# Fused layernorm, gated linear attention, MLP and mixture of experts: the last hidden group of a unit split first, weight maxima and copies in pieces, and one norm output on ScalarE

## The chip, the cores and the metric

The kernel runs on one core of one Trainium2 chip. The metric is the device time of one execution in microseconds (us), the median of several runs. The kernel before takes 971.5 us (three runs, 970.17 to 978.72).

## The reference, cut to what matters

The input is 4 sequences of 1024 tokens with 256 features. Two blocks read the same normalized tokens and both are added to the input:

```python
xn  = layernorm(x)                       # no weights, eps 1e-5
out = x + attn(xn) + ffn(xn)

def attn(x):                             # 4 heads, key width 32, value width 64
    h = rms(x, attn_norm_w)
    q, k, v = h @ Wq, h @ Wk, h @ Wv
    glog = log_sigmoid(h @ Wgk1 @ Wgk2 + bgk2) / 16
    o = gla(q, k, v, glog)               # chunks of 64 tokens; S = S * exp(b_last) + kd^T v
    o = rms(o, gnorm_w) * silu(h @ Wg)
    x2 = o @ Wo + x
    n = rms(x2, mlp_norm_w)
    return x2 + (silu(n @ W_gate) * (n @ W_up)) @ W_down      # hidden width 704

def ffn(x):                              # 8 experts, each token takes 2
    n = rms(x, norm_scale)
    c, ids = top2(softmax(n @ w_router))
    # expert: (val * silu(gate)) @ w_down, width 704
    return x + sum_j c_j * expert[ids_j](n)
```

## The kernel before, in words

**Attention stage.** The 4096 tokens are 32 tiles of 128. `body` (one function of this name on each engine) works on several tiles at once: the statistics of tile i, the scaling and first products of tile i-1, the gates and keys of the next older, the linear attention behind it, and the output product and second norm of tile i-5. Eight steps stand in the program one behind another, the rest is a loop of eight steps. VectorE makes `xn` (the layernorm's output, L936) and `xr`, ScalarE and VectorE split each operand of a product into an fp16 part and the fp16 rest, and a product is three matmuls on these parts (L1281, L1282, L1283). Keys are copied by ScalarE from a bank into `ken`, a buffer that is zero outside the head's chunk, twice a tile (L698, L699); the state matmuls read it into bank 4. GpSimd takes powers (`rhp`, L511), products and the layout of the state.

**Units.** After the tiles come 56 units. A unit takes gathered or plain rows of normalized tokens through one expert: up product (256 to 2 x 704), silu and product, down product (704 to 256). The first 16 units (DU = 16) are dense ones of 256 tokens for the shared MLP, which is held as expert 0; then 31 units of two tiles and 9 of one tile for the experts 1 to 8. The step of unit i does on TensorE: the transposes of unit i, the up product of unit i-1 in three groups (n = 0, 1, 2) on two pairs of banks, and the down product of unit i-2. On ScalarE: the scaled output `yo` of unit i-3, the fp16 part `xT_h` of unit i, and for each group of unit i-1 the silu `sg` and the fp16 part `hT_h` of the group before. On VectorE: `xT_l`, the product `hid` of each group, and the rest `hT_l`. The third group is special, as 704 is 5.5 x 128: three half silus, two products, and its fp16 parts are made in the next step, after the next unit's first `sg` and `hid`.

**The experts' weights.** During the dense units the experts 1 to 8 are prepared, one in two steps. SyncE loads the fp32 weights of an expert into `stage_u` (1.4 MB) and `stage_d` (0.77 MB) with `weights(e)`, two buffers each. VectorE takes maxima of their absolute values (`amax_up`, L859 to L863, `amax_dn`), TensorE spreads each over the partitions (`spread_up`, `spread_dn`, L1378), VectorE makes the scales (`scale_up`, `scale_dn`), ScalarE writes the fp16 copy into `wall` (`hi_up`, L679; `hi_dn`, L684 and L686, where the first pass scales in place), and VectorE the rest (`lo_up`, L897; `lo_dn`, L901 and L906). In an odd step VectorE does the up maximum after group 0 and the up scale and down maximum after group 2, and ScalarE both copies of the up weights at the step's end; in the even step after it VectorE does the down scale and the rests, ScalarE the down copies.

**GpSimd in the units.** It makes the per-unit scale columns `usc` and `ysc`, adds `b_sb` or `yo` to the output in memory by DMA (L628), sends the tokens' routing pairs to `meta` by indirect DMA (L638), makes the indices `idg` (L586) from the table that SyncE reads back, and gathers the rows `xg` of a later unit (L594).

The order on every engine is that of the code; what stands between engines are semaphores. The names in a row are those of the code, and `L1448` is the first transpose of a step on TensorE.

## Time and profile before

| what | value |
|---|---|
| median of three runs | 971.5 us |
| profiled execution, its own time | 970.9 us |
| its span | 969.0 us |
| TensorE (PE) busy | 859.4 us, 89% |
| VectorE (DVE) busy | 628.3 us, 65% |
| ScalarE (ACT) busy | 540.1 us, 56% |
| GpSimd (POOL) busy | 509.8 us, 53% |
| mean granted TensorE clock | 0.97 |

The profile is one execution on the chip. Busy time is the share of the span in which an engine worked on instructions that count; weight loads of TensorE stand apart as PEld. The tiles of attention end at about 278 us, the dense units run to 507 us, the paired and single units fill the rest. A stage is read from its own windows and timelines, since a share of the span is a mean over all three.

### The profile page before, as it was taken

Reading aid. Unit: us, or ns where it says so; the run is one execution under the profiler, and the core shown is the slowest. Engines: PE = TensorE matmul, PEld = TensorE weight load, DVE = VectorE, ACT = ScalarE, POOL = GpSimd, SP = SyncE. Lnnn points to the kernel's source line nnn. Section 1 sums busy time; section 2 is a strip of 40 time slices with the busy share of each in tenths; the row PEclk is TensorE's granted clock in tenths of the full one; section 3 lists DMA queues with packets and bytes.
Section 4 is the critical chain, followed back from the end, with each engine's and each line's share of the span. In section 5 each row is a group of like instructions: output and inputs, shape, how many; then the busy total and the mean of one; then the engine's idle time right before and its main releaser. Section 6 shows DMA issues by size and latency. Waiting matters only on the chain.

```text
span 969.0 us, 27564 instructions
## 1 busy us (share of the span) xinstructions
PE 859.4 (89%) x8679; PEld 711.2 (73%) x8680; DVE 628.3 (65%) x1600; ACT 540.1 (56%) x1194; POOL 509.8 (53%) x676
## 2 busy tenths in 40 slices
PE   1779989989966778999879999999999999999995
PEld 1456667667645666888768888888888888888773
DVE  5799989989967788788886444444444444443331
ACT  1567767778745356566665545455445554544442
POOL 4357767767621046577634455555555555545332
PEclk9899999999978989999999999999999999999999
DMA  9341222215101339988942222322222222222110
GB/s 127 78 144 61 78 68 70 82 66 179 61 32 60 90 38 132 126 132 131 132 42 51 51 46 47 47 45 42 43 43 47 48 47 43 48 40 40 20 20 1
DMA packets 64129, 65.40 MB, mean 67 GB/s; under 512 B 18736, under 2 KB 59216, under 8 KB 64048
## 3 DMA queue, kind: packets, MB, share of 16 engines
q1 hardware_dynamic: 43152, 41.54, 20.4%
q0 software_dynamic: 20192, 22.05, 15.0%
q8 instruction: 44, 0.72, 0.3%
q10 hardware_dynamic: 704, 0.79, 0.3%
q14 instruction: 37, 0.30, 0.1%
HBM read 38.91 MB, written 26.35 MB: 67 GB/s over the span
## 4 chain that ended last, share of the span: by engine, by line
PE 51%; issue 18%; POOL 11%; DVE 7%; DMA 6%; ACT 3%; SPq 1%; POOLq 0%; DVEq 0%; ACTq 0%
PE bank L1281 16%; PE bank L1283 15%; PE bank L1282 15%; DMA xg<-rows 5%; POOL rhp L511 3%; PE bank L1448 2%; POOL qbd L542 2%; POOL og L521 2%; POOL xs L537 2%; DVE pm L859 2%; PE bank L1497 1%; PE bank L1496 1%; POOL b_sb L527 1%; DVE hid L1190 1%; ACT wall L679 1%
## 5 line engine op out<-in xcount | busy, mean ns | idle before, releaser
L1281 PE MATMUL bank<-xT_h,wall 128*128 128x256 f16 (+1 forms) x1232 | 329.9, 268 | 14.6 <-DVE hid L1190 12.6
L1283 PE MATMUL bank<-xT_h,wall 128*128 128x256 f16 (+1 forms) x1232 | 329.7, 268 | 0.0
L1282 PE MATMUL bank<-xT_l,wall 128*128 128x256 f16 (+1 forms) x1232 | 328.3, 267 | 0.0
L1281 PEld LDWEIGHTS bank<-xT_h,wall 128*128 (+1 forms) x1232 | 121.5, 99 | 35.6 <-DVE hid L1190 13.4
L1190 DVE SCALAR_TENSOR_TENSOR hid<-bank,usc,sg 128x512 f32<-128x512 f32 (+1 forms) x112 | 79.2, 707 | 98.5 <-PE bank L1283 94.6
L1281 PE MATMUL bank<-wall,hT_h 128*128 (+1 forms) x515 | 140.5, 273 | 1.8 <-DVE hT_h L1174 1.6
L1282 PE MATMUL bank<-wall,hT_h 128*128 (+1 forms) x515 | 140.5, 273 | 0.0
L1283 PE MATMUL bank<-wall,hT_l 128*128 (+1 forms) x515 | 140.4, 273 | 0.0
L1283 PEld LDWEIGHTS bank<-xT_h,wall 128*128 (+1 forms) x1232 | 121.5, 99 | 15.4
L1282 PEld LDWEIGHTS bank<-xT_l,wall 128*128 (+1 forms) x1232 | 122.0, 99 | 13.0
L628 POOL DMA_INDIRECT out_x<-yo,ids x71 | 114.2, 1608 | 28.8 <-issue 25.8
L806 ACT ACTIVATE sg<-bank,usc 128x512 f32<-128x512 f32 (+1 forms) x112 | 73.1, 654 | 91.5 <-PE bank L1283 86.7
L1179 DVE SCALAR_TENSOR_TENSOR xT_l<-bank,xT_h 128x512 f16<-128x512 f32 (+1 forms) x56 | 36.3, 649 | 127.2 <-ACT xT_h L796 127.0
L591 POOL COPY usc<-ext 128x2 f32 (+1 forms) x56 | 22.3, 399 | 170.3 <-DVE hid L1196 170.1
L779 ACT ACTIVATE hT_h<-hid 128x512 f16<-128x512 f32 (+1 forms) x168 | 99.2, 591 | 16.9 <-DVE hid L1190 13.1
L791 ACT ACTIVATE yo<-bank,ysc 128x256 f32<-128x256 f32 x103 | 43.5, 468 | 90.8 <-PE bank L1497 90.8
L638 POOL DMA_INDIRECT meta<-pairs,slot_i x64 | 72.4, 1130 | 28.6 <-issue 19.2
L594 POOL DMA_INDIRECT xg<-rows,idg x71 | 72.7, 1024 | 23.9 <-issue 23.9
L1170 DVE TENSOR_TENSOR hT_l<-hid,hT_h 128x512 f16<-128x512 f32 (+1 forms) x112 | 71.6, 639 | 0.0
L1193 DVE SCALAR_TENSOR_TENSOR hid<-bank,usc,sg 64x256 f32<-64x256 f32 (+1 forms) x56 | 26.3, 469 | 59.0 <-ACT sg L810 57.9
L808 ACT ACTIVATE sg<-bank,usc 64x256 f32<-64x256 f32 (+1 forms) x56 | 25.2, 451 | 68.5 <-PE bank L1283 68.3
L511 POOL TENSOR_TENSOR rhp<-rh,half 128x4 f32<-128x4 f32 x32 | 32.6, 1020 | 51.1 <-DVE rh L927 51.0
(248 smaller groups left out, 2005.0 us busy)
## 6 DMA issues: line engine op xcount, KB each, us to landing
stage_u<-in_wup SPq DMA_DIRECT2D x9, 1408.0 KB, 10.0
stage_d<-in_wdn SPq DMA_DIRECT2D x9, 512.0 KB
xin<-in_x SPq DMA_DIRECT2D x32, 128.0 KB, 2.2
rows<-xr SPq DMA_DIRECT2D x32, 128.0 KB, 1.9
rows<-n_sb SPq DMA_DIRECT2D x32, 128.0 KB, 1.7
out_x<-b_sb SPq DMA_DIRECT2D x32, 128.0 KB, 1.7
xg<-rows SPq DMA_DIRECT2D x16, 256.0 KB
out_x<-yo POOLq DMA_DIRECT2D x16, 256.0 KB, 17.5
```

What stands on the lines that cost most here:

```text
L511: g.tensor_tensor(rhp[:], rh[:], half[:], ALU.pow).then_inc(sem("rhp_ready"), 1)
L594: g.indirect_dma_start(out=xg[:, x_.q, a, :], out_offset=None, in_=rows, in_offset=bass.IndirectOffsetOnAxis(ap=idg[:, x_.q, a:a + 1], axi ...
L628: g.indirect_dma_start(out=out, out_offset=bass.IndirectOffsetOnAxis(ap=ids[:, w.q, a:a + 1], axis=0), in_=yo[:, w.q, a, :], in_offset=Non ...
L638: g.indirect_dma_start(out=meta, out_offset=bass.IndirectOffsetOnAxis(ap=slot_i[:, m_, k:k + 1], axis=0), in_=pairs[:, m_, k, :], in_offse ...
L779: s.activation(hT_h[:, m_.q, 2 * n:2 * n + 2, 0:w], hid[:, g_, 0:2 * w].rearrange("p (c n) -> p c n", c=2), ACT.Copy).then_inc(sem("hth_re ...
L791: s.activation(yo[:, y.q, a, :], bank[5 + y.q][:, a * D:(a + 1) * D], ACT.Copy, scale=ysc[:, y.q, a:a + 1]).then_inc(sem("y_ready"), 1)
L806: s.activation(sg[:, g_, 0:2 * w], gb[:, 0:2 * w], ACT.Silu, scale=usc[:, m_.q, 0:1]).then_inc(sem("sg_ready"), 1)
L1170: v.tensor_tensor(hT_l[:, m_.q, 2 * n:2 * n + 2, 0:w], hid[:, g_, 0:2 * w].rearrange("p (c n) -> p c n", c=2), hT_h[:, m_.q, 2 * n:2 * n + ...
L1190: v.scalar_tensor_tensor(hid[:, g_, 0:2 * w], vb[:, 0:2 * w], usc[:, m_.q, 1:2], sg[:, g_, 0:2 * w], ALU.mult, ALU.mult).then_inc(sem("h_r ...
L1281: m.matmul(outp, hi, whi, start=first, stop=False, skip_group_check=True)
L1282: m.matmul(outp, hi, wlo, start=False, stop=False, skip_group_check=True)
L1283: return m.matmul(outp, lo, whi, start=False, stop=last, skip_group_check=True)
```

## The change

**Before the tiles.** The scaling of the rows of `Wo` by the head norm's weight was two instructions ahead of the maxima of the weights. It is now one, behind the weight scale, and takes in `ew3[:, 1:2]`, the factor which `gs` no longer carries (`gs` becomes a plain product).

**Attention tiles.** `xn` is made by ScalarE (an Identity activation with scale `sd` and bias `nmr` = -mean x rstd; VectorE makes the column `nmr`). `ken` is one copy; the state matmuls contract the 64 rows of the chunk, and the second chunk's go to bank 3, so `at` waits for them too.

**Units.** The order is new for the fp16 parts of the last group, which come at the start of the step after, ahead of `yo` and `xT_h` on ScalarE and of `xT_l` on VectorE. The third gate chunk of the last group goes to the `vb` bank, which joins the two last `hid` products to one, and the last silu waits for that bank. Dense units read their scales from `ext`, without `usc` and `ysc`. The preparation of an expert is: SyncE loads the up weights in an even step and the down weights in the next odd step; in the odd step VectorE takes the up maximum in two pieces (groups 0 and 1) and the down maximum after group 2; in the even step TensorE spreads both maxima at once, VectorE makes both scales, ScalarE copies the up weights in two pieces (groups 1 and 2), VectorE makes their rests there; in the next odd step ScalarE copies the down weights in one pass (group 0) and VectorE makes their rests (group 2).

The diff, cut:

```diff
+                weights_up(e)
+                weights_dn(e)
+
+            def weights_up(e):
+
                 s_ = e % 2
                 if e >= 2:
                     sp.wait_ge(sem("up_lo"), 2 * (e - 2) + 2)
+                sp.dma_start(stage_u[s_][:], wup[e].rearrange("k p n -> p k n")).then_inc(sem(f"stage_u_in{s_}"), 16)
+
+            def weights_dn(e):
+
+                s_ = e % 2
+                if e >= 2:
                     dn_free(sp, e - 2)
-                sp.dma_start(stage_u[s_][:], wup[e].rearrange("k p n -> p k n")).then_inc(sem(f"stage_u_in{s_}"), 16)
...
                 if r % 2 == 0:
-                    weights(r // 2 + 1)
+                    weights_up(r // 2 + 1)
+                elif r // 2 + 1 <= E:
+                    weights_dn(r // 2 + 1)
...
-                s.activation(st_, st_, ACT.Copy, scale=fd[:]).then_inc(sem("dn_fit"), 1)
-                act.wait_ge(sem("dn_fit"), e + 1)
-                s.activation(part(e, DNH, KH * D), st_, ACT.Copy).then_inc(sem("dn_hi"), 1)
+                s.activation(part(e, DNH, KH * D), st_, ACT.Copy, scale=fd[:]).then_inc(sem("dn_hi"), 1)
...
                     wait(act, sem("m_done"), b.i - 1)
-                    s.activation(ken[0:CH, bp, 0, :], bank[4][0:CH, P:2 * P], ACT.Copy).then_inc(sem("ken_ready"), 1)
-                    s.activation(ken[CH:P, bp, 1, :], bank[4][CH:P, P:2 * P], ACT.Copy).then_inc(sem("ken_ready"), 1)
+                    s.activation(ken[:, bp, :], bank[4][:, P:2 * P], ACT.Copy).then_inc(sem("ken_ready"), 1)
...
                 if 0 <= i - 1 < NT:
+                    act.wait_ge(sem("nmr_ready"), l.i + 1)
+                    wait(act, sem("x2_ready"), l.i - U + 1)
+                    wait(act, sem("xs_ready"), l.i - U + 1)
+                    s.activation(xn[:, l.q, :], xin[:, l.q, :], ACT.Identity, scale=sd[:, lp, 0:1], bias=nmr[:, lp:lp + 1]).then_inc(sem("xn_ready"), 1)
...
+                if 0 <= i - 2 < NU:
+                    high(u.back(2), 2, i - 2)
                 if 0 <= i - 3 < NU:
 
...
-                            s.activation(sg[HT:P, g_, 0:w], gb[0:HT, w:2 * w], ACT.Silu, scale=usc[0:HT, m_.q, 0:1]).then_inc(sem("sg_ready"), 1)
+                            s.activation(sg[HT:P, g_, w:2 * w], gb[0:HT, 0:w], ACT.Silu, scale=gs_[0:HT]).then_inc(sem("sg_ready"), 1)
+                            s.activation(sg[0:HT, g_, 0:w], gb[HT:P, 0:w], ACT.Silu, scale=gs_[HT:P]).then_inc(sem("sg_ready"), 1)
+                            act.wait_ge(sem("v_done"), m_.i * 3 + (n + 1))
+                            s.activation(sg[HT:P, g_, 0:w], bank[2 + 2 * g_][0:HT, w:2 * w], ACT.Silu, scale=gs_[0:HT]).then_inc(sem("sg_ready"), 1)
...
-                        elif i >= 2:
-                            high(m_.back(1), 2, i - 2)
-                        if i == 4 and n == 0:
-                            act.wait_ge(sem("wo_done"), NT)
-                            hi_up(2, 0)
-                            hi_up(2, 1)
-                        if n == 1 and i % 2 == 0 and 4 <= i <= DU:
+                        if i == 1 and n == 1:
+                            hi_dn(1)
+                        if i % 2 == 0 and 4 <= i <= DU:
+                            if i == 4 and n == 0:
+                                act.wait_ge(sem("wo_done"), NT)
+                            if i == 8 and n == 0:
+                                phase1_done(act)
+                                act.wait_ge(sem("slots_ready"), 2)
+                                act.wait_ge(sem("etab_ready"), 1)
+                            if n > 0:
+                                hi_up(h, n - 1)
+                        if i % 2 == 1 and 5 <= i <= DU + 1 and n == 0:
                             hi_dn(h)
...
-                        hi_up(h + 1, 0)
-                        hi_up(h + 1, 1)
...
-            def amax_up(e, n):
-                dve.wait_ge(sem(f"stage_u_in{e % 2}"), (e // 2 + 1) * 16)
-                v.tensor_reduce(pm[:], stage_u[e % 2][:], AX, ALU.max, apply_absolute_value=True).then_inc(sem("pm_steps"), 1)
...
+            def amax_up(e, n, ks=(0, 1)):
+                for k in ks:
+                    dve.wait_ge(sem(f"stage_u_in{e % 2}"), (e // 2 + 1) * 16)
+                    v.tensor_reduce(pm[:, k:k + 1], stage_u[e % 2][:, k, :], AX, ALU.max, apply_absolute_value=True).then_inc(sem("pm_steps"), 1)
...
-                v.tensor_tensor(part(e, DNL, KF * D), stage_d[e % 2][:, 0:KF, :].rearrange("p c n -> p (c n)"), part(e, DNH, KF * D), ALU.subtract).then_inc(sem("dn_lo0" if e == 0 else "dn_lo"), 1)
...
+                v.scalar_tensor_tensor(part(e, DNL, KF * D), stage_d[e % 2][:, 0:KF, :].rearrange("p c n -> p (c n)"), fd[:], part(e, DNH, KF * D),
+                                       ALU.mult, ALU.subtract).then_inc(sem("dn_lo0" if e == 0 else "dn_lo"), 1)
+                v.scalar_tensor_tensor(part(e, DNL + KF * D, D, HT), stage_d[e % 2][HT:P, KF, :], fd[HT:P, :], part(e, DNH + KF * D, D, HT),
+                                       ALU.mult, ALU.subtract).then_inc(sem("tail_lo"), 1)
...
-                    wait(dve, sem("x2_ready"), l.i - U + 1)
-                    wait(dve, sem("xs_ready"), l.i - U + 1)
-                    v.tensor_scalar(xn[:, l.q, :], xin[:, l.q, :], mv[:, lp, 0:1], sd[:, lp, 0:1], ALU.subtract, ALU.mult).then_inc(sem("xn_ready"), 1)
+                    wait(dve, sem("xn_ready"), l.i - 1)
+                    v.tensor_scalar(nmr[:, lp:lp + 1], mv[:, lp, 0:1], sd[:, lp, 0:1], -1.0, ALU.mult, ALU.mult).then_inc(sem("nmr_ready"), 1)
...
-                    v.scalar_tensor_tensor(gs[:, bp, :], bank[2][:, DV:2 * DV], ew3[:, 1:2], sig[:], ALU.mult, ALU.mult).then_inc(sem("gs_ready"), 1)
+                    v.tensor_tensor(gs[:, bp, :], bank[2][:, DV:2 * DV], sig[:], ALU.mult).then_inc(sem("gs_ready"), 1)
...
-                    dve.wait_ge(sem("a_done"), b.i + 1)
+                    dve.wait_ge(sem("m_done"), b.i + 1)
                     wait(dve, sem("o_done"), b.i)
...
-            for k in range(KD):
-                v.tensor_scalar(w1r[:, k, CO:NC1], w1r[:, k, CO:NC1], gnw_sb[:], None, ALU.mult).then_inc(sem("wo_scaled"), 1)
...
+            v.tensor_scalar(w1r[:, :, CO:NC1], w1r[:, :, CO:NC1], gnw_sb[:], ew3[:, 1:2], ALU.mult, ALU.mult).then_inc(sem("wo_scaled"), 1)
...
-                A, B = i % 2 == 1 and 5 <= i < DU, i % 2 == 0 and 6 <= i <= DU
+                A, B = i % 2 == 1 and 5 <= i < DU, i % 2 == 0 and 4 <= i <= DU
...
+                if 0 <= i - 2 < NU:
+                    low(u.back(2), 2, i - 2)
...
-                        if n < 2:
-                            dve.wait_ge(sem("v_done"), m_.i * 3 + (n + 1))
-                            v.scalar_tensor_tensor(hid[:, g_, 0:2 * w], vb[:, 0:2 * w], usc[:, m_.q, 1:2], sg[:, g_, 0:2 * w],
-                                                   ALU.mult, ALU.mult).then_inc(sem("h_ready"), 1)
-                        else:
-                            v.scalar_tensor_tensor(hid[HT:P, g_, w:2 * w], gb[HT:P, w:2 * w], usc[HT:P, m_.q, 1:2], sg[HT:P, g_, w:2 * w],
-                                                   ALU.mult, ALU.mult).then_inc(sem("h_ready"), 1)
-                            dve.wait_ge(sem("v_done"), m_.i * 3 + (n + 1))
-                            v.scalar_tensor_tensor(hid[:, g_, 0:w], vb[:, 0:w], usc[:, m_.q, 1:2], sg[:, g_, 0:w],
-                                                   ALU.mult, ALU.mult).then_inc(sem("h_ready"), 1)
+                        dve.wait_ge(sem("v_done"), m_.i * 3 + (n + 1))
+                        vs = usc[:, m_.q, 1:2] if i - 1 >= DU else ext[:, 1, 0:1]
+                        v.scalar_tensor_tensor(hid[:, g_, 0:2 * w], vb[:, 0:2 * w], vs, sg[:, g_, 0:2 * w],
+                                               ALU.mult, ALU.mult).then_inc(sem("h_ready"), 1)
                         if n > 0:
                             low(m_, n - 1, i - 1)
-                        elif i >= 2:
-                            low(m_.back(1), 2, i - 2)
-                        if A and n == 0:
-                            amax_up(h + 1, 1)
+                        if A and n < 2:
+                            amax_up(h + 1, 1, (n,))
                         if A and n == 2:
-                            scale_up(h + 1, fnw_sb, 7)
                             amax_dn(h + 1)
+                        if n == 2 and i % 2 == 1 and 5 <= i <= DU + 1:
+                            lo_dn(h)
                         if B and n == 0:
...
-                            scale_dn(h)
-                            lo_up(h, 0)
-                        if B and n == 1:
-                            lo_up(h, 1)
-                        if B and n == 2:
-                            lo_dn(h)
+                            dve.wait_ge(sem("all_dn"), h + 1)
+                            scale_up(h, fnw_sb, 7)
+                            scale_dn(h, 7, P)
+                        if B and n > 0:
+                            lo_up(h, n - 1)
...
+                    pe.wait_ge(sem("ken_ready"), b.i + 1)
+                    pe.wait_ge(sem("v_ready"), b.i + 1)
...
-                    pe.wait_ge(sem("ken_ready"), 2 * b.i + 2)
-                    pe.wait_ge(sem("v_ready"), b.i + 1)
+                    mb = [bank[4][:, 0:dv], bank[3][:, NH * CH:NH * CH + dv]]
                     for c_ in range(2):
+                        t_ = slice(c_ * CH, (c_ + 1) * CH)
                         for n in range(NH):
-                            ins = m.matmul(bank[4][n * dk:(n + 1) * dk, c_ * dv:(c_ + 1) * dv], ken[:, bp, c_, n * dk:(n + 1) * dk],
-                                           v_sb[:, bp, n * dv:(n + 1) * dv], start=True, stop=True)
+                            ins = m.matmul(mb[c_][n * dk:(n + 1) * dk], ken[t_, bp, n * dk:(n + 1) * dk],
+                                           v_sb[t_, bp, n * dv:(n + 1) * dv], start=True, stop=True)
...
-                            chunk(gb[:, 0:w], GCOL[4])
-                            chunk(gb[:, w:2 * w], GCOL[5]).then_inc(sem("g_done"), 1)
+                            chunk(gb[:, 0:w], GCOL[4]).then_inc(sem("g_done"), 1)
+                            chunk(vb[:, w:2 * w], GCOL[5])
                             chunk(vb[:, 0:w], VCOL[4]).then_inc(sem("v_done"), 1)
...
-                            spread_both(2, bank[7])
-                        if n == 0 and i % 2 == 0 and 6 <= i <= DU:
-                            spread_dn(h)
-                    if i % 2 == 1 and 5 <= i < DU:
-                        spread_up(h + 1)
+                        if n == 0 and i % 2 == 0 and 4 <= i <= DU:
+                            if i == 4:
+                                pe.wait_ge(sem("x2_ready"), NT)
+                            pe.wait_ge(sem("am_up"), h)
+                            pe.wait_ge(sem("am_dn"), h)
+                            spread_both(h, bank[7])
```

On VectorE, in the odd steps of the dense units (here with the preparation of expert 3; `pm`, `pmn`, `pr` are the maxima), the rows before are:

```order
L1179 SCALAR_TENSOR_TENSOR xT_l<-bank,xT_h 128x512
L1190 SCALAR_TENSOR_TENSOR hid<-bank,usc,sg 128x512
L1173 TENSOR_TENSOR hT_l<-hid,hT_h 128x256
L1174 TENSOR_TENSOR hT_h<-hid,hT_h 64x256
L859 TENSOR_REDUCE pm<-stage_u 128x2
L861 TENSOR_TENSOR pmn<-pm,nabs 128x2
L863 TENSOR_REDUCE pr<-pmn 128x1
L1190 SCALAR_TENSOR_TENSOR hid<-bank,usc,sg 128x512
L1170 TENSOR_TENSOR hT_l<-hid,hT_h 128x512
L1193 SCALAR_TENSOR_TENSOR hid<-bank,usc,sg 64x256
L1196 SCALAR_TENSOR_TENSOR hid<-bank,usc,sg 128x256
L1170 TENSOR_TENSOR hT_l<-hid,hT_h 128x512
```

and now:

```order
L1191 TENSOR_TENSOR hT_l<-hid,hT_h 128x256
L1192 TENSOR_TENSOR hT_h<-hid,hT_h 64x256
L1199 SCALAR_TENSOR_TENSOR xT_l<-bank,xT_h 128x512
L1210 SCALAR_TENSOR_TENSOR hid<-bank,ext,sg 128x512
L879 TENSOR_REDUCE pm<-stage_u 128x1
L1210 SCALAR_TENSOR_TENSOR hid<-bank,ext,sg 128x512
L1188 TENSOR_TENSOR hT_l<-hid,hT_h 128x512
L879 TENSOR_REDUCE pm<-stage_u 128x1
L882 TENSOR_TENSOR pmn<-pm,nabs 128x2
L884 TENSOR_REDUCE pr<-pmn 128x1
L1210 SCALAR_TENSOR_TENSOR hid<-bank,ext,sg 128x512
L1188 TENSOR_TENSOR hT_l<-hid,hT_h 128x512
```

The parts of the last group (`128x256`, `64x256`) went ahead of `xT_l`, the maximum became two pieces behind the first and the second `hid`, and the last `hid` is one of 128x512.

On ScalarE, from the end of the step in which the up weights are copied (`wall<-stage_u`) into the next, before:

```order
L808 ACTIVATE sg<-bank,usc 64x256
L809 ACTIVATE sg<-bank,usc 64x256
L810 ACTIVATE sg<-bank,usc 64x256
L779 ACTIVATE hT_h<-hid 128x512
L679 ACTIVATE wall<-stage_u_159,fu 128x1408 x2
L791 ACTIVATE yo<-bank,ysc 128x256 x2
L796 ACTIVATE xT_h<-bank 128x512
L806 ACTIVATE sg<-bank,usc 128x512
L779 ACTIVATE hT_h<-hid 128x512
```

and now:

```order
L834 ACTIVATE sg<-bank,ext 64x256
L835 ACTIVATE sg<-bank,ext 64x256
L837 ACTIVATE sg<-bank,ext 64x256
L795 ACTIVATE hT_h<-hid 128x512
L694 ACTIVATE wall<-stage_u,fu 128x1408
L795 ACTIVATE hT_h<-hid 128x512
L812 ACTIVATE yo<-bank,ext 128x256 x2
L818 ACTIVATE xT_h<-bank 128x512
L832 ACTIVATE sg<-bank,ext 128x512
L699 ACTIVATE wall<-stage_d,fd 128x1536
```

The copies of `stage_u` stood together ahead of `yo` and `xT_h`; now they stand behind the second and the third group of a step, the part `hT_h` of the last group stands between them and `yo`, and the copy of `stage_d` behind the next step's first silu.

## Rows read from the trace of the kernel before

**Rows 1.** Timeline of DVE, attention stage: start us, us, engine, line, operation [idle before]:
```profile
108.98 0.16 DVE L927 TENSOR_SCALAR rh<-ss 128x4 f32<-128x4 f32 x1
...
109.50 0.41 DVE L936 TENSOR_SCALAR xn<-xin,mv,sd 128x256 f32<-128x256 f32 x1
...
110.56 0.41 DVE L951 TENSOR_TENSOR og<-bank,rhp 128x256 f32<-128x256 f32 x1
...
116.09 0.16 DVE L927 TENSOR_SCALAR rh<-ss 128x4 f32<-128x4 f32 x1
```

**Rows 2.** Windows: length, busy PE, PEld, DVE, ACT, POOL (instructions), clock, DMA share, GB/s:
```profile
147.00:193.00 46.00, 44.45 (x613) 32.29 (x613) 44.95 (x169) 36.41 (x112) 34.31 (x45) 1.00 0.24 80
388.36:506.73 118.37, 107.72 (x955) 94.66 (x955) 98.12 (x171) 76.79 (x117) 70.12 (x76) 0.99 0.84 113
```

**Rows 3.** Timeline of POOL, same attention tile:
```profile
109.22 1.02 POOL L511 TENSOR_TENSOR rhp<-rh,half 128x4 f32<-128x4 f32 x1 [0.31 <-DVE rh L927]
```

**Rows 4.** Timeline of PE, same attention tile:
```profile
112.55 0.33 PE L1351 MATMUL bank<-ident,og 128*128 128x128 f32 x1 [0.30 <-POOL og L521]
```

**Rows 5.** Timeline of PE, dense steps and two paired steps:
```profile
341.25 0.55 PE L1378 MATMUL bank<-ident,pr 128*128 128x128 f32 x1 [7.86 <-DVE pr L867]
...
363.52 0.28 PE L1281 MATMUL bank<-xT_h,wall 128*128 128x256 f16 x1 [4.88 <-DVE hid L1190]
...
371.84 0.27 PE L1448 MATMUL bank<-ident,xg 128*128 128x128 f32 x1
...
388.36 0.47 PE L1448 MATMUL bank<-ident,xg 128*128 128x128 f32 x1 [3.89 <-DMA xg<-rows]
...
478.10 0.27 PE L1448 MATMUL bank<-ident,xg 128*128 128x128 f32 x1
...
506.73 0.33 PE L1448 MATMUL bank<-ident,xg 128*128 128x128 f32 x1 [3.60 <-DMA xg<-rows,idg]
...
520.02 0.27 PE L1448 MATMUL bank<-ident,xg 128*128 128x128 f32 x1
...
531.38 0.27 PE L1448 MATMUL bank<-ident,xg 128*128 128x128 f32 x1
```

**Rows 6.** Timeline of DVE, two late dense steps:
```profile
431.02 0.69 DVE L1179 SCALAR_TENSOR_TENSOR xT_l<-bank,xT_h 128x512 f16<-128x512 f32 x1 [2.39 <-ACT xT_h L796]
...
435.71 0.75 DVE L1190 SCALAR_TENSOR_TENSOR hid<-bank,usc,sg 128x512 f32<-128x512 f32 x1
...
438.79 0.49 DVE L1193 SCALAR_TENSOR_TENSOR hid<-bank,usc,sg 64x256 f32<-64x256 f32 x1
...
440.31 1.49 DVE L901 TENSOR_TENSOR wall<-stage_d,wall 128x1280 f16<-128x1280 f32 x1
...
443.55 0.42 DVE L1173 TENSOR_TENSOR hT_l<-hid,hT_h 128x256 f16<-128x256 f32 x1
...
444.45 3.09 DVE L859 TENSOR_REDUCE pm<-stage_u 128x2 f32<-128x2816 f32 x1
...
455.87 0.69 DVE L1179 SCALAR_TENSOR_TENSOR xT_l<-bank,xT_h 128x512 f16<-128x512 f32 x1 [2.39 <-ACT xT_h L796]
```

**Rows 7.** Timeline of ACT, dense stage:
```profile
291.16 1.28 ACT L806 ACT_TABLE_LOAD   x1
...
426.95 1.47 ACT L679 ACTIVATE wall<-stage_u,fu 128x1408 f16<-128x1408 f32 x1 [2.51 <-DVE fu L879]
```

**Rows 8.** Timeline of ACT, attention tile:
```profile
107.78 0.50 ACT L749 ACTIVATE n_sb<-x,r 128x256 f32<-128x256 f32 x1
...
112.29 0.47 ACT L723 ACTIVATE v_sb<-bank,ew 128x256 f32<-128x256 f32 x1 [0.76 <-PE bank L1283]
```

**Rows 9.** Timeline of POOL, end of dense stage and end of program:
```profile
481.57 0.18 POOL L619 COPY ysc<-ext 128x2 f32<-128x2 f32 x1 [4.50 <-ACT yo L791]
...
501.73 0.19 POOL L586 COPY idg<-meta_sb 128x2 int32<-128x2 int32 x1 [12.86 <-DMA meta_sb<-meta]
...
962.30 1.58 POOL L628 DMA_INDIRECT out_x<-yo,ids  x1 [3.05 <-DMA out_x<-yo,ids]
```

108 lines of the change are left out of this document (41 added, 67 removed).

## Prediction

> **What bounds the kernel now.** I read the windows by stage and the timelines of single engines in one repeating piece of each, then the rows in which TensorE stood idle; the question is each time which wait ends last.
>
> The program has three stretches. The attention part repeats one tile every 7.11 us: the op `rh` starts at 108.98 and again at 116.09 [rows 1]. Over 46 us of it VectorE is busy 44.95 and TensorE 44.45 [rows 2], so neither has room, and a ring closes the period: `rh` on VectorE, the power `rhp` on GpSimd (109.22 to 110.24 [rows 3]), the product `og` (first half, L951) on VectorE at 110.56, the second `og` product on GpSimd, the transpose on TensorE, which stood 0.30 us for it [rows 4], then ScalarE, VectorE and `rh` again. Of this ring only one place is queueing: `rhp` ends at 110.24, its reader starts at 110.56, because VectorE is still at `xn` and its followers.
>
> The paired stage after 506.73 has a step of 11.36 us (520.02 to 531.38) with TensorE never idle [rows 5]. I call that the pace of TensorE.
>
> The dense stage lies between. In it each step should also take 11.36, but from 388.36 to 506.73 nine steps take 118.37 us, 13.2 each [rows 2, 5]. VectorE shows why: two steps last from 431.02 to 455.87, 24.85 us, and its only idle time in them is 2.39, waiting for ScalarE's `xT_h` [rows 6]. So 22.46 us of VectorE work plus that stall set the pair, against 22.72 for TensorE. The stall hangs on this: both copies of an expert's up weights stand on ScalarE in one piece ahead of `yo` and `xT_h`, and wait themselves 2.51 for `fu` [rows 7]. Earlier the same stage has long holes of TensorE: 7.86 at 341.25 and 4.88 at 363.52, both for VectorE, one like them before, and 3.89 at 388.36 for a load of `xg` [rows 5].
>
> **The change part by part.** The sum is made against the profiled execution's 970.9 us, 0.6 below the median of 971.5.
>
> *Before the tiles.* The two scalings of `Wo`'s rows, each of the size and form of `xn` (0.41 [rows 1], less where they overlap), leave VectorE's path ahead of the weight scale; one wider instruction comes back after `fw`, where ScalarE copies `w1h` anyway. I take 0.5 off, with 0 and 0.8 as ends.
>
> *Attention tiles.* VectorE loses `xn` (0.41 long, and that is nearly its slot) and one pointer operand of `gs`; it gains the column `nmr`, about 0.15 by the length of `rh` [rows 1]. That is 0.3 less queue ahead of `og`, but `og` cannot start before `rhp` ends at 110.24, so the ring gains 110.56 less 110.31, 0.25 us. The ends are 0 (another link closes) and 0.45 (all of `xn`). ScalarE gets the activation for `xn`: `n_sb`, the same size with one pointer, takes 0.50 [rows 8]; even 0.65 minus the second `ken` copy fits the 0.76 in which ScalarE waits ahead of `v_sb` [rows 8]. If that cover were gone `xh` would be late by 0.4, and with it TensorE. The Trainium skill ("ScalarE: Activation LUTs", What ACT_TABLE_LOAD costs) gives each pointer operand 93 ns and would make this op 0.59 by estimate; it changes nothing in the sum. `at` now waits for all matmuls of the state update too; by TensorE's order these end just before `at` comes up. Some 22 tiles at the full period give 5.5. In the first tiles ScalarE also loses one of two passes over the down weights, worth 0 to 1.5; I take 0.5. Together with the 0.5 above: **6.5 us**.
>
> *Early dense steps.* The hole at 341.25 and the one before it stay: what VectorE does ahead of them (the routing arithmetic, the maxima of expert 2) is the same list, with one product per unit instead of two (two of about 0.49 become one of 0.75, 0.23 less [rows 6]) but two low parts of the last group (0.42 each, the row at 443.55 is one [rows 6]) now stand ahead of the first product. The hole at 363.52 shrinks: the low down weights of expert 2 (the larger piece 1.49 [rows 6], with the small one 1.9) leave the list ahead of it, products are joined, low parts added, and it comes 2.5 earlier, with 0.8 and 4 as ends (the second if TensorE also keeps its full clock there). From there to the next step TensorE also waited for the spread of the up maxima; that one is now in the next step with the other. By that the step at 371.84 starts 4.4 earlier. The step after it (388.36) had 16.52 for its predecessor; at 11.36 plus 0.4 for a late product plus 1.5 for `xg`, 13.2, it gains 3.3 more. **7.7 us** in all, ends 3 and 13.
>
> *Later dense steps.* First VectorE: 22.46 less 0.5 for two joined products plus 0.1 for a maximum in two pieces (3.09 in one [rows 6]) and 0.05 for the low parts with a multiplication, 22.1. I laid the new order against TensorE's pace. In an odd step a half maximum (1.55) fits between two products; the odd step's tail (down maximum, low down weights) runs 3.0 into the even step; there the first product ends 5.2 after the step's start and TensorE needs it at 5.7; the even step ends 1.5 over and the lag is gone by the next product. ScalarE does one weight copy behind each group, and none stands ahead of `xT_h`. So the pair goes at TensorE's pace with half a microsecond to spare. The loads: SyncE now issues 1.4 MB, then `xg`, then 0.77 MB a step later, where all 2.2 MB stood ahead of the `xg` that TensorE waited for; behind SyncE's new wait for the down stage only the next `xg` is queued, 19 us ahead of its reader. I take 11.5 a step, 103.5 for nine. The last of them cannot start at will: GpSimd sends the last routing scatters only after `yo` (481.57, 3.47 after the step at 478.10), reads the table back at 501.73, gathers, and TensorE starts at 506.73, 28.6 after 478.10 [rows 5, 9]. Without ScalarE's block `yo` is 3.0 earlier and this chain is 25.6; two steps are 23.0, so 2.6 of waiting stays, where the row has 3.60. 118.4 less 106.1 makes **12.3 us**, ends 0 (a pair stays at 24.85) and 16.
>
> *After it.* The last expert's low weights now come in steps 16 and 17 and hold TensorE about 0.8 and 0.4: 1.2 given back, at most 3. In the paired stage TensorE has no idle time to give. At the end the last down product starts over 1 us earlier, but the last scatter (962.30) waits for the one before [rows 9]: nothing.
>
> Sum: 6.5 + 7.7 + 12.3 - 1.2 = 25.3; 970.9 - 25.3 = 945.6, and with the median's 0.6 **946 us**.
>
> **The rivals.**
> 1. *Forecast, 0.55*: 946, own range 939 to 953.
> 2. *The late dense steps find another bound, 0.27.* The transfer engines are busy 0.84 of the nine steps [rows 2], and VectorE's reserve per pair is 0.6. If a pair takes 24 instead of 23, four and a half pairs cost 4.5 more, and `xg` rows late by 1 to 4 us, as the 3.89 of [rows 5], come on top: 950 to 962, I say 956. For it: 0.84 in 118 us would be 0.93 in 106. Against: the single batch of 2.2 MB is split.
> 3. *The attention ring does not shorten, 0.12.* TensorE's hole there is only 0.30, and the state matmuls or `xn` through ScalarE may take up the 0.25: 952.
> 4. *The last group ahead of the first product stalls every double step, 0.04.* ScalarE's high part and VectorE's low parts of the last group (0.85) now precede the first product, and TensorE's third group waits for that product. If it came over 1.5 late in the 40 steps at TensorE's pace, each 0.7 of excess costs 28 and the kernel ends slower, about 975; it decides from 0.65 a step. Against it: VectorE idles there.
> 5. *The activation for `xn` swaps tables, 0.02.* The one swap in the trace costs 1.28 [rows 7]; two in each of 32 tiles are 82, so 1027. Against it, the instruction list of ScalarE shows no added load. No row shows this function; the Trainium skill ("ScalarE: Activation LUTs", Table sets: the hidden batching unit) says identity sits in every set, and by it this rival falls.
>
> **Chances.** 1 per cent is about what a measurement of this kernel tells from no change. Faster by more than that (below 961.8): cases 1, 3 and nearly all of 2, 0.92. Within it: 0.05. Slower: 0.03. The range 935 to 962 takes in the ends of cases 1 to 3: below, 946 less 4 for the attention tiles, 3.5 for the dense pace and 3 for the early holes; above, rival 2's end.
>
> **What would show it.** `rh` to `rh` at 6.9 instead of 7.11, TensorE's hole before the `og` transpose gone or at 0.1; the hole at 341 still there, that at 363 half as long; TensorE without a wait for the up maxima in odd steps; nine steps from the seventh in 104 to 108; the first gathered step still waiting 2 to 3; 11.4 a step after it as before. Wrong would be: steps of 12 and more in the late dense stage (then rival 2, and whether `xg` or a product is waited for says which half), or a period of 7.1 in attention (rival 3).

## The result, and the profile after

The changed kernel takes 961.4 us (four runs, 958.54 to 963.8) against 972.8 of the kernel before (four runs): the ratio is 0.986, with an interval of 0.984 to 0.989. It is faster by 1.4%, where 946 us, 2.6%, was forecast. The profiled execution took 961.37 us. The page of the profile after, its head and the busy time of three engines:

```profile
span 959.3 us, 27461 instructions
...
PE 855.1 (89%) x8679; PEld 710.6 (74%) x8680; DVE 613.1 (64%) x1552; ACT 536.4 (56%) x1185; POOL 503.7 (53%) x643
```

The span is 9.7 us shorter. By stretches, with the starts of the dense steps on TensorE (the first transpose of each) and the forecast beside them:

| stretch | before | after | gained | forecast |
|---|---|---|---|---|
| start to VectorE's first operation on the weights | 9.98 | 12.78 | -2.8 | 0 |
| from there to the first dense step | 267.9 | 260.9 | 7.0 | 6.5 |
| dense steps 0 to 6 | 110.5 | 101.4 | 9.1 | 7.7 |
| steps 7 to 13 | 89.7 | 89.3 | 0.4 | 9.2 |
| steps 14 and 15 | 28.6 | 31.1 | -2.5 | 3.0 |
| from step 16 to the end | 462.3 | 463.8 | -1.6 | -1.2 |

(The forecast of 12.3 for the nine steps is given in its two parts here: seven steps at 11.5, and the chain of 25.6 for two.) The stretches came within 0.5 us of the forecast or better, but for the start and the nine late dense steps, 7 to 15; these nine are 14.4 us short.

The windows of the changed kernel; the columns are those of [rows 2]. The second is the seven steps, the third the two steps of the chain:

```profile
147.00:193.00 46.00, 45.09 (x612) 32.44 (x612) 44.45 (x175) 38.48 (x116) 36.56 (x48) 1.00 0.23 74
375.04:464.34 89.30, 83.94 (x743) 74.33 (x742) 74.52 (x125) 55.11 (x87) 59.66 (x51) 0.96 1.03 125
464.34:495.46 31.12, 25.68 (x214) 21.51 (x212) 24.74 (x41) 16.67 (x27) 9.19 (x9) 0.95 0.76 87
```

In the seven steps TensorE is busy for all but 5.4 us; the share of the transfer engines (next to last) is 1.03, where the kernel before had 0.88 in the same seven steps. Over all nine it is 0.96, against the 0.84 of [rows 2]. What TensorE waited for in the nine steps (waits of 375.04 to 495.47; sum, times, longest):

```profile
PE bank L1440 <- DMA xg<-rows: 6.4, 2, 4.3
PE bank L1440 <- DMA xg<-rows,idg: 3.0, 1, 3.0
PE bank L1440 <- issue: 1.1, 1, 1.1
```

No wait for VectorE or ScalarE is left. The waits for `pr` (the up maximum), which five steps of the kernel before had, are gone:

```profile
PE bank L1378 <- DVE pr L863: 5.1, 5, 1.4
```

That line is the kernel before's, over its nine steps. Loads of `xg` stand in their place. On the timeline of TensorE:

```profile
402.67 0.48 PE L1440 MATMUL bank<-ident,xg 128*128 128x128 f32 x1 [4.31 <-DMA xg<-rows]
...
452.93 0.33 PE L1440 MATMUL bank<-ident,xg 128*128 128x128 f32 x1 [1.06 <-issue]
...
479.19 0.33 PE L1440 MATMUL bank<-ident,xg 128*128 128x128 f32 x1 [2.09 <-DMA xg<-rows]
...
495.46 0.33 PE L1440 MATMUL bank<-ident,xg 128*128 128x128 f32 x1 [3.04 <-DMA xg<-rows,idg]
```

An additional price stands behind the first of them: the step from 402.67 to 416.76 has no hole and takes 14.09 at a granted clock of 0.80, where the odd steps at full clock take 11.35. So the seven steps are 45.4 (four odd ones at 11.35) and 35.4 (three even ones at 11.80), 80.8, plus 5.4 of waiting and 2.7 of lower clock, 88.9 of the 89.3.

The rows that came 4.31 us late were not issued late. SyncE issued them right behind the up weights of one expert:

```profile
376.06 0.37 SPq L384 DMA_DIRECT2D stage_u<-in_wup  x1
376.48 0.47 SPq L432 DMA_DIRECT2D xg<-rows  x1
```

TensorE was ready for them at 398.36, 22 us later, and had them at 402.67.

The two steps before the sixteenth are a chain of transfers. GpSimd's last routing scatter, SyncE's read of the table, and the indices, after; and, for the kernel before, the scatter and the read that [rows 9] do not hold:

```profile
471.37 0.97 POOL L653 DMA_INDIRECT meta<-pairs,slot_i  x1 [0.30 <-issue]
...
483.17 0.37 SPq L472 DMA_DIRECT2D meta_sb<-meta  x1
...
490.34 0.19 POOL L603 COPY idg<-meta_sb 128x2 int32<-128x2 int32 x1 [18.00 <-DMA meta_sb<-meta]
```

```profile
487.90 0.97 POOL L638 DMA_INDIRECT meta<-pairs,slot_i  x1 [0.30 <-issue]
...
494.57 0.37 SPq L451 DMA_DIRECT2D meta_sb<-meta  x1
```

SyncE reads once all scatters have landed. From the end of the last issue to the read it is 10.8 us after (472.34 to 483.17), 5.7 before (488.87 to 494.57). Counted from the fourteenth step the last scatter is issued 2.8 earlier (7.0 behind its start, not 9.8), the landing takes 5.1 longer, the rest is the same: 28.6 - 2.8 + 5.1 makes 30.9 of the measured 31.1. The landing is not the same from run to run: in the three later profiles of the changed kernel it took 11.2, 8.5 and 5.5 us, and the two steps 32.2, 29.6 and 25.5, so once they came at the forecast of 25.6.

### The profile page after: what moved, and what is told of

Its sections match the earlier page's. It is cut to its first block, busy times and chain, and to the rows that moved or that the text cites. A ratio compares the mean times of both kernels' runs of the same rounds, so it can differ in the third digit from the quotient of the medians.

```text
span 959.3 us, 27461 instructions
## 1 busy us (share of the span) xinstructions
PE 855.1 (89%) x8679; PEld 710.6 (74%) x8680; DVE 613.1 (64%) x1552; ACT 536.4 (56%) x1185; POOL 503.7 (53%) x643
## 4 chain that ended last, share of the span: by engine, by line
PE 56%; issue 18%; POOL 12%; DVE 6%; DMA 4%; ACT 2%; POOLq 0%; SPq 0%; DVEq 0%; ACTq 0%
PE bank L1284 18%; PE bank L1286 16%; PE bank L1285 16%; POOL rhp L531 3%; DMA xg<-rows 3%; PE bank L1440 2%; POOL qbd L563 2%; POOL og L541 2%; POOL xs L558 2%; PE bank L1488 1%; PE bank L1487 1%; POOL b_sb L547 1%; DVE hid L1210 1%; DVE wall L918 1%; DVE pm L879 1%
## 5 line engine op out<-in xcount | busy, mean ns | idle before, releaser
L1210 DVE SCALAR_TENSOR_TENSOR hid<-bank,usc,sg 128x512 f32<-128x512 f32 (+1 forms) x120 | 82.9, 691 | 162.0 <-PE bank L1286 115.5
L1284 PEld LDWEIGHTS bank<-xT_h,wall 128*128 (+1 forms) x1232 | 121.6, 99 | 32.6 <-DVE hid L1210 11.4
L795 ACT ACTIVATE hT_h<-hid 128x512 f16<-128x512 f32 (+1 forms) x168 | 99.4, 592 | 28.0 <-DVE hid L1210 26.7
L832 ACT ACTIVATE sg<-bank,usc 128x512 f32<-128x512 f32 (+1 forms) x80 | 51.2, 639 | 90.0 <-PE bank L1286 87.7
L611 POOL DMA_INDIRECT xg<-rows,idg x71 | 76.1, 1072 | 24.9 <-issue 24.0
L608 POOL COPY usc<-ext 128x2 f32 x40 | 16.0, 401 | 136.6 <-DVE hid L1210 136.3
L812 ACT ACTIVATE yo<-bank,ysc 128x256 f32<-128x256 f32 x71 | 30.3, 471 | 66.8 <-PE bank L1488 66.8
L1284 PEld LDWEIGHTS bank<-wall,hT_h 128*128 128x128 f16 x515 | 50.6, 98 | 8.2 <-issue 1.5
L1286 PEld LDWEIGHTS bank<-wall,hT_l 128*128 128x128 f16 x515 | 50.6, 98 | 6.4 <-issue 0.7
```

Of the source, the lines that this page charges most:

```text
L611: g.indirect_dma_start(out=xg[:, x_.q, a, :], out_offset=None, in_=rows, in_offset=bass.IndirectOffsetOnAxis(ap=idg[:, x_.q, a:a + 1], axi ...
L795: s.activation(hT_h[:, m_.q, 2 * n:2 * n + 2, 0:w], hid[:, g_, 0:2 * w].rearrange("p (c n) -> p c n", c=2), ACT.Copy).then_inc(sem("hth_re ...
L832: s.activation(sg[:, g_, 0:2 * w], gb[:, 0:2 * w], ACT.Silu, scale=gs_).then_inc(sem("sg_ready"), 1)
L1210: v.scalar_tensor_tensor(hid[:, g_, 0:2 * w], vb[:, 0:2 * w], vs, sg[:, g_, 0:2 * w], ALU.mult, ALU.mult).then_inc(sem("h_ready"), 1)
L1284: m.matmul(outp, hi, whi, start=first, stop=False, skip_group_check=True)
L1286: return m.matmul(outp, lo, whi, start=False, stop=last, skip_group_check=True)
```

## The experiments

Times are compared with the kernel before beside them, on the same chip: from job to job that kernel took 977 to 989 us, more than it took at first, while kernels with little crowding of transfers kept their steps. So profiles are read by stretches. "Nine steps" are 7 to 15, counted from step 0, from the start of step 7 to the start of step 16. The kernel before was profiled with its steps in the first job alone, so a comparison of steps with it goes across jobs.

**Small weight loads, in both kernels (e1).**

```diff
-    sp.dma_start(stage_u[s_][:], wup[e]...)
+    c_ = NUP if e < 4 else 64
+    sp.dma_start(stage_u[s_][:, :, 0:c_], wup[e]...[:, :, 0:c_])
-    sp.dma_start(stage_d[s_][:, 0:KF - 1, :], wdn[e, 0:(KF - 1) * P, :]...)
+    k_ = KF - 1 if e < 4 else 1
+    sp.dma_start(stage_d[s_][:, 0:k_, :], wdn[e, 0:k_ * P, :]...)
```

> The changed kernel, but the weight loads of experts 4 to 8 bring only a small piece (64 of 1408 columns up, one of five blocks down), so what is computed with them is not the reference's. Nine steps from the seventh to the sixteenth took 120.4 us in the changed kernel, where 106.1 were forecast. Theory (the loads hold the stage: the rows xg stand behind 1.4 MB in SyncE's queue and come late): TensorE's waits for xg of 4.31, 1.06 and 2.09 us go, and the lower clock after two of them (2.3 and 1.5) with them; the nine steps take 105 to 109 and the kernel 946 to 951. Rival (the lists of VectorE or ScalarE hold the new order as well): the nine steps stay above 114 and the kernel above 955.

> The kernel before, with the same small loads for experts 4 to 8. Theory (before, the lists of VectorE and ScalarE held a pair of steps at 24.8 us, so the reordering took away a real bound, and the loads lay just under it): only the waits for xg go (3.89 ahead of the seventh step, 1.80 ahead of the thirteenth), a pair stays at 24.5 to 25, nine steps take 113 to 116 of 118.4, and the kernel 963 to 968. Rival (the loads held the kernel before too): pairs at 23, nine steps below 110, kernel below 962.

The changed kernel took 950.6 us, the kernel before 967.9, where the whole kernel before took 986.7 beside them. Their nine steps, changed and before:

```profile
375.18:485.15 109.97, 104.30 (x955) 93.58 (x953) 99.60 (x166) 71.40 (x114) 68.43 (x60) 0.99 0.61 61
```

```profile
386.34:503.47 117.13, 107.34 (x956) 94.72 (x954) 101.91 (x177) 77.75 (x120) 74.77 (x80) 0.99 0.52 54
```

All seven steps of the changed kernel then run at 11.35 and 11.80 but one, and the rows `xg` of dense units are never waited for; only the chain is left (4.8 us of waiting, 28.2 from step 14 to step 16). In the kernel before, pairs of steps stay at 24.1 to 25.1 (the first of them is 27.0), and TensorE waits 5.4 us for maxima and 2.7 for the chain: whole loads account for little of its 118.4. Both forecasts of the nine steps were missed by about 1 us (110.0 for 105 to 109, 117.1 for 113 to 116), and neither rival came. So the reordering did take the old bound away, and whole loads take 7 us or more of it back in the changed kernel, whose nine steps took 117.3 to 125.5 in its four profiles.

**Smaller additions to the output (e3).**

```diff
-    g.dma_start(out[...], yo[:, w.q], accum_op=ALU.add)
+    c_ = 64 if 3 <= i - 3 < 13 else D
+    g.dma_start(out[...][:, :, 0:c_], yo[:, w.q, :, 0:c_], accum_op=ALU.add)
```

> The changed kernel, but the additions of the dense units 3 to 12 to the output move 64 of 256 columns, so the output misses part of the MLP. Theory of the whole volume (GpSimd's additions and SyncE's loads share the transfer engines; their time rose from 0.177 to 0.303 of the stage): loads go faster, most of the waits for xg go, kernel 948 to 954. Rival (SyncE's queue alone, volume and order of its own transfers): the waits stay within 2 us of 7.5 in all, kernel 957 to 962.

968.0 us (ratio 0.981, 0.980 to 0.983), and 118.9 for the nine steps, with waits for `xg` of 5.1, 3.7 and some smaller ones. The time is above both cases, but the kernel before took 986.7 in this job, so it does not compare with 961.4; the waits decide, and they did not shrink. SyncE's queue took as much of the transfer engines as in the changed kernel (queue, packets, MB, share):

```profile
q1 hardware_dynamic: 15803, 11.15, 68.9%
```

A quarter of the bytes in as many packets helped the loads nothing.

**The changed kernel again, another queue for xg, swapped loads, and earlier scatters.** One chip, four kernels.

```diff
 # e4: on ScalarE behind xT_h of unit i, for units 8 to 15; not on SyncE
+    s.dma_start(xg[:, q], rows[...unit i + 2...]).then_inc(sem(f"x_den{q}"), 16)
 # e5: SyncE
-    if r % 2 == 0:
+    if r % 2 == 1:
         weights_up(r // 2 + 1)
-    elif r // 2 + 1 <= E:
-        weights_dn(r // 2 + 1)
+    elif r >= 8:
+        weights_dn(r // 2)
+ weights_dn(E)
 # e6: e5, and GpSimd
-    if 4 <= i < DU - 1:              # three tiles a step
+    if 4 <= i <= 12:                 # four tiles for i < 9, then three
```

> The changed kernel again, beside the three below on one chip. Both theories expect the ratio of before, 0.984 to 0.989, and the same picture: TensorE waits for xg 6 to 15 us in the dense steps 7 to 16.

> The changed kernel with all its transfers, but the rows xg of the dense units 8 to 15 are loaded through ScalarE's DMA queue, issued behind xT_h, and not through SyncE's. With small weight loads the nine steps took 110.0 us, with the whole ones 120.4. Theory of the queue (xg is late because it stands behind a batch of weights in one queue): TensorE's waits for xg go, the nine steps take 108 to 112, and the kernel is 8 to 12 us faster than the changed one beside it. Rival (the transfer engines as a whole are the bound in this stretch): xg or the additions come late all the same, waits of 4 us or more remain, and the kernel is within 3 us of the changed one.

> The changed kernel, but SyncE issues the load of the next dense unit's rows ahead of each batch of weights that waits for a buffer, where the batch stood ahead of it: xg of the odd unit, then the up weights, xg of the even unit, then the down weights. Volume and queue are the same. Theory of the queue: each xg has a free step ahead of it, it lands within 12 us, the waits for xg go but for those behind a batch that is slow, and the kernel is 6 to 11 us faster than the changed one beside it. Rival (volume): the wait moves to the maxima, which then stand idle for stage_u or stage_d; the kernel is within 3 us.

> The kernel of the run before (loads swapped), and GpSimd sends the routing scatters in nine steps (four tiles in each of the first five, then three) and not in eleven, so the table is complete two steps earlier. With small weight loads the sixteenth step still waited 4.83 us for the chain scatters, table, gather, 28.2 us from the fourteenth step on. Theory (this chain is a bound of its own): the wait ahead of the sixteenth step and the lower clock behind it go, 3 to 7 us more than the swap alone. Rival (more scatters in a step delay the additions and the loads, whose engines they share): no more than 1 us, or slower than the swap alone.

| kernel | time | ratio to before (interval) | nine steps | largest waits in them |
|---|---|---|---|---|
| changed | 961.4 | 0.985 (0.983 to 0.988) | 117.3 | `xg` 0.9, 1.6, 1.0, 2.2, chain 4.8 |
| xg by ScalarE's queue | 958.9 | 0.981 (0.978 to 0.984) | 118.6 | maxima 1.7 and 0.6, chain 7.6 |
| loads swapped | 957.4 | 0.981 (0.978 to 0.984) | 115.2 | maximum 1.3, chain 7.1 |
| swapped, scatters in nine steps | 954.7 | 0.980 (0.975 to 0.986) | 113.2 | down maximum 5.9 |

TensorE's waits in the kernel with swapped loads:

```profile
PE bank L1441 <- DMA xg<-rows,idg: 7.1, 1, 7.1
PE bank L1285 <- DVE hid L1211: 1.6, 2, 0.9
PE bank L1383 <- DVE pr L889: 1.3, 1, 1.3
```

Both ways of getting `xg` past the weights do what the theory of the queue said of the rows, no step waits for them, and not what it said of the time: 2.5 and 4.0 us, not 6 to 12. The wait moves on, to the weights (VectorE stands 2.39 us for `stage_d` ahead of its maximum at 413.16 in the swapped kernel) and to the landing of the last scatters. With earlier scatters the chain is no bound, step 16 waits for nothing, and the hole comes back in step 8, where VectorE waits 7.79 for `stage_d`. The Trainium skill ("DMA: Bandwidth & Descriptors", Issuing engines are not separate DMA queues) says that transfers of all issuing engines interleave on the same 16 transfer engines, and a second issuer saves only the time of the issue. For the kernel's time the runs agree (2.5 us, and the nine steps 118.6 against 117.3); for the rows that had stood behind a batch they differ, their waits went.

**xn back on VectorE; the split of the loads alone; later scatters; half of the scatters.**

```diff
 # e7: the changed kernel
-    s.activation(xn[...], xin[...], ACT.Identity, scale=sd..., bias=nmr...)
-    v.tensor_scalar(nmr[...], mv[...], sd[...], -1.0, ALU.mult, ALU.mult)
+    v.tensor_scalar(xn[...], xin[...], mv[...], sd[...], ALU.subtract, ALU.mult)
 # e8: the kernel before
     if r % 2 == 0:
-        weights(r // 2 + 1)
+        weights(r // 2 + 1, dn=False)
+    elif r // 2 + 1 <= E:
+        weights(r // 2 + 1, up=False)
 # e9: e5, and four tiles of scatters a step in the last five of nine steps, not the first
 # e10: the changed kernel
-    for k in range(TOPK):
+    for k in range(1):
-    sp.wait_ge(sem("meta_out"), 16 * NT * TOPK)
+    sp.wait_ge(sem("meta_out"), 16 * NT)
```

> The changed kernel with xn made by VectorE as before (ken, the state matmuls, gs and all of the units stay changed). The period from rh to rh fell from 7.12 to 6.85 us. Theory (xn stood ahead of the product og in the ring): the period goes back to 7.05 to 7.12 and the kernel is 5 to 6 us slower than the changed one. Rival (ken, one copy less on ScalarE, or the state matmuls shortened the ring): the period stays at 6.85 to 6.95 and the kernel within 2 us of the changed one.

The period is 7.05 to 7.06 us. So `xn` is 0.21 of the 0.27 by which the ring shortened, and the rest of the attention edits 0.06. The stretch from the first operation on the weights to the first dense step took 269.1 us; it is 267.9 to 270.3 in four profiles with the order before and 260.1 to 262.8 in the four of the changed kernel. The time (978.9, ratio 0.989, 0.982 to 0.996) does not bear on it, since its nine steps took 131.6 us, with waits for `xg` of 6.0 and 4.3 among others.

> The kernel before, with the one edit to the loads alone: SyncE issues the up weights of an expert after an even dense unit's rows and the down weights after the next odd one's, as the changed kernel does. VectorE's and ScalarE's lists stay the old ones, with pairs of steps of 24.8 us. Theory (the split puts the rows of every dense unit behind a batch and the last down weights beside the last scatters): the scatters' landing (from the end of the last issue to the read of the table, 5.7 us before, 10.8 changed) becomes 8 to 12, waits for xg rise by 1 to 4 in the nine steps, kernel 2 to 8 us slower than the kernel before. Rival (what crowds the transfers is only that the same volume comes in less time): with the old pace the split costs nothing, kernel within 2 us of the kernel before.

Both cases missed: 974.7 us beside 988.1, ratio 0.986 (0.978 to 0.994), so the split alone makes the old order faster, in this job by as large a share as the whole change did in the first (0.986). Where the 13 us went can't be read, as the kernel before has no profile from this job. The last scatters landed in 4.4 us, and dense step 6 took 12.2 us (16.5 in the profile of before). Waits for `xg` of 1.5 and 4.2 did appear, and the nine steps took 123.9. The split is not what lengthened the landing.

> The kernel with swapped loads, and GpSimd sends the routing scatters of three tiles in each of four steps and then of four in each of five, so the table is complete two steps earlier. With four tiles in the first five steps the chain ahead of the sixteenth step was gone, but the down weights of expert 4 came 7.8 us late. Theory (the early steps are crowded, the later ones have room): no wait at the sixteenth step and none of 5.9 us in the eighth; the nine steps take 106 to 110, kernel 2 to 6 us faster than with four tiles first, 948 to 953 by that chip. Rival (the crowding only moves): a hole of 3 us or more in the steps 8 to 12, kernel 953 to 957.

The rival: a hole of 6.0 us in step 10, again for the down maximum, 964.8 us (ratio 0.978, 0.971 to 0.985). Moving the scatters moves the hole.

> The changed kernel with the routing scatter of each token's first expert alone (32 in place of 64), so the output lacks the second expert's part. Adding less to the output per packet had not helped (it was slower by 6 us). Theory (the scatters, packets of 8 bytes, are what slows the loads beside them): the waits for xg in the nine steps fall below 2 us in all, the landing of the last scatters to 6 to 8 us, the nine steps take 107 to 112. Rival (volume of SyncE's loads): waits for xg stay at 4 to 8 us, nine steps 115 to 120.

945.2 us (ratio 0.956, 0.949 to 0.962). The nine steps:

```profile
374.15:478.13 103.98, 103.98 (x954) 93.68 (x952) 96.01 (x162) 70.68 (x112) 37.41 (x35) 1.00 0.61 130
```

TensorE is busy for 103.98 of 103.98 us at full clock; chain and steps are both at their floor (the scatters land in 4.4, and steps 14 and 15 take 11.80 and 11.37). The transfers in that window: by queue, packets, MB, share of 16 engines, first of the changed kernel in its nine steps, then of this one.

```profile
q1 hardware_dynamic: 15842, 11.20, 65.3%
q0 software_dynamic: 4023, 2.51, 30.3%
...
stage_u<-in_wup SPq DMA_DIRECT2D x4, 1408.0 KB, 15.2
```

```profile
q1 hardware_dynamic: 15440, 10.84, 40.9%
q0 software_dynamic: 3099, 2.48, 18.9%
...
stage_u<-in_wup SPq DMA_DIRECT2D x4, 1408.0 KB, 7.2
```

SyncE's queue q1 moves as much in as many packets. They take 42.5 us of engine time (0.409 x 104) where they took 78.6 (0.653 x 120.4), and an up batch lands in 7.2 us in the median, not 15.2. What was taken out is 25 of the 48 scatters in the window, each of 128 rows of 8 bytes, next to no bytes. The chip is not the reason: e7, with nearly the changed kernel's lists and all scatters, ran on the same one, and its queue q1 in the nine steps (131.6 us) took 86.7.

```profile
q1 hardware_dynamic: 16177, 11.52, 65.9%
```

So the loads are slow because of the scatters beside them. Whether it is their writes or GpSimd's issuing of them, about 1 us each, is not separated, as the edit takes out both. The Trainium skill ("DMA: Bandwidth & Descriptors", Specifications) asks for transfers of at least 512 bytes for full rate, below which the engine reads, modifies and writes. The trace does not show that step: it does not list the rows of 8 bytes one by one (halving took 924 packets off queue q0, for 3200 rows). That the time of the transfers beside them nearly doubles is what these rows show.

In the kernel before SyncE's transfers were as slow, 77.2 us of engine time in its nine steps (0.652 x 118.4):

```profile
q1 hardware_dynamic: 15424, 10.82, 65.2%
q0 software_dynamic: 3792, 2.42, 17.7%
...
stage_u<-in_wup SPq DMA_DIRECT2D x4, 1408.0 KB, 10.7
```

From there to the changed kernel it is GpSimd's queue q0 that took more, 21.0 and 36.5 us.

**Half of the scatters in the kernel before, and three versions on one chip.** The edit of e11 is that of e10; e12, e13 and e14 are the changed kernel, e6 and e5 again. All four ran on one chip, beside the kernel before.

> The kernel before with the routing scatter of each token's first expert alone (32 in place of 64), so the output lacks the second expert's part. With the same cut the changed kernel took 945.2 us and its nine steps 104.0, no step waiting. Theory (the forecast had the work on the engines right, and only the transfers, crowded by the scatters, took the gain back): the lists still hold a pair at 24.8, the nine steps take 111 to 115, the kernel 962 to 968, so 17 to 23 us above the changed kernel with the same cut. Rival (the scatters cost the kernel before as much, and the reordering of the dense steps is worth little with or without them): the nine steps below 108 and the kernel below 958.

```profile
385.93:498.89 112.96, 105.51 (x956) 93.99 (x955) 100.07 (x177) 74.88 (x118) 49.73 (x54) 1.00 0.63 120
```

That is its window, and these are TensorE's waits in it:

```profile
PE bank L1378 <- DVE pr L863: 7.5, 5, 1.9
```

and its SyncE queue, with the landing of the up weights:

```profile
q1 hardware_dynamic: 15424, 10.82, 45.5%
...
stage_u<-in_wup SPq DMA_DIRECT2D x4, 1408.0 KB, 6.5
```

The numbers of the theory held: pairs of 24.8, 113.0 for the nine steps, 963.0 us (ratio 0.975, 0.972 to 0.978), and TensorE's only waits are the five for the up maximum. With the same edit the changed kernel's steps are 9.0 us shorter and its span 16.6 (944.4 against 961.0, from two chips). But the first half of the rival came too: beside 987.8 for the kernel before, halving the scatters is worth 24.9 us to the old order. The same edit takes 25.0 us off the changed kernel (970.2 in this job, e12 below, and 945.2 on the other chip). So the change gains 17.6 us with all scatters and 17.7 with half of them (962.96 against 945.23); in kernel time the scatters cost both orders about as much.

> The changed kernel beside the other three on one chip. Both theories expect a ratio of 0.98 to 0.99 to the kernel before; the transfers differ from chip to chip, so its nine steps may take 115 to 130 us.

> Swapped loads and scatters in nine steps with four tiles in the first five, once more, beside the changed kernel. It was 6.7 us below it by medians of four. Theory (the chain ahead of the sixteenth step is a bound of its own, and the rows go ahead of the weights): 3 to 9 us faster than the changed kernel. Rival (the crowding moves with the scatters): within 3 us of it.

> Swapped loads alone, once more. It was 4.0 us below the changed kernel by medians of four. Theory (position in the queue is a part of the loss): 2 to 7 us faster than the changed kernel. Rival (the loads are slow by the scatters beside them, and their order does not matter): within 2 us of it.

970.2 us (ratio 0.981, 0.978 to 0.985) for the changed kernel, 967.2 (0.980, 0.976 to 0.984) with swap and earlier scatters, 967.4 (0.978, 0.975 to 0.982) with the swap alone. Both are 3 us better, as they were 6.7 and 4.0 better on the other chip. Each of these differences lies within its intervals, so none is shown. Position in the queue is at most a small part of the loss.

**The preset of the routing table, later (e15; e16 adds the swapped loads, e17 is the changed kernel beside them).** The changed kernel's first operation on the weights started between 10.2 and 14.05 us in the profiles with its start, and at 9.75 to 9.98 in the four with the old one.

```diff
-    g.dma_start(meta..., padm[:]).then_inc(sem("meta_set"), 16)     # at the start
     for i in range(2 * U):
         body(i // U, i % U, i)
+        if i == 5:
+            g.dma_start(meta..., padm[:]).then_inc(sem("meta_set"), 16)
```

> The changed kernel, but GpSimd issues the preset of the routing table (71 KB in packets of 8 bytes) after its sixth tile and not at the program's start. VectorE's first operation on the weights waits for the last of the small loads; it started at 9.75 to 9.98 us in four profiles of the order before, and at 10.2 to 14.05 in twelve of the changed one, where one memset less stands ahead of that preset. Theory (the preset's packets crowd the first loads): the first operation starts at 9 us or earlier, the kernel is 1.5 to 4 us faster than the changed one. Rival (something else delays those loads): it starts at 10 to 12 as before, the kernel within 1 us.

> The late preset and the swapped loads together. Theory: the two gains add, 4 to 9 us faster than the changed kernel beside it. Rival (both are within what the transfers vary from run to run): within 3 us of it.

> The changed kernel as the comparison for the two above on one chip. Both theories expect a ratio of 0.98 to 0.99 to the kernel before.

The changed kernel took 966.7 us (ratio 0.979, 0.974 to 0.983), with the later preset 981.0 (0.993, 0.990 to 0.996), and 979.1 with the swap too. The step about the start held in part: the first operation came at 9.67 (10.00 with the swap too), not 10.64; that is the level of the order before, and not the 9 or earlier that was expected. The kernel as a whole went the other way, by 14.3 us, and 10.1 of them are there by the first dense step (282.67 against 272.62). VectorE in the tiles beside the preset, issued at 60.9:

```profile
73.56 0.17 DVE L947 TENSOR_SCALAR rh<-ss 128x4 f32<-128x4 f32 x1
...
88.69 0.62 DVE L943 TENSOR_SCALAR xr<-xin,mv,sd 128x256 f32<-128x256 f32 x1 [8.38 <-POOL sd L552]
89.23 1.00 DVE L947 TENSOR_SCALAR rh<-ss 128x4 f32<-128x4 f32 x1
```

One tile took 15.67 us in place of 6.85. GpSimd stood 10.28 us for the write `out_x<-b_sb`, VectorE behind it, and rows `xr` landed in 15.9 us in the median, where they take 2.3 in the same stretch of the changed kernel. The preset itself took 25.7, about as long as at the start (26.7 in the changed kernel's first profile). Small writes next to tiles that need their transfers soon are worse than at the start.

## Why the prediction was wrong where it was

*Attention tiles: right.* 7.0 us for 6.5. The period is 6.85 for 6.9. `rhp` and `og` in the changed kernel (GpSimd and VectorE), and `xn` on ScalarE:

```profile
108.88 1.02 POOL L531 TENSOR_TENSOR rhp<-rh,half 128x4 f32<-128x4 f32 x1 [0.30 <-DVE rh L946]
```

```profile
109.93 0.42 DVE L970 TENSOR_TENSOR og<-bank,rhp 128x256 f32<-128x256 f32 x1
```

```profile
110.69 0.59 ACT L730 ACTIVATE xn<-xin,nmr,sd 128x256 f32<-128x256 f32 x1
```

`og` starts 0.03 behind the end of `rhp`, where [rows 1, 3] had 0.32 between them; that was the queueing to be taken out. TensorE has no hole ahead of the transpose of `og` at 111.95. `xn` is 0.59, as estimated from the figure of the Trainium skill ("ScalarE: Activation LUTs", What ACT_TABLE_LOAD costs), against 0.65 allowed. Rival 3 fell, and so did rival 5: no tile is 2.6 us longer. The start, which the prediction costed at nothing beyond `Wo`, lost 2.8 in this profile. One memset less stands ahead of the preset of the table, which is issued at 2.79 us and not at 3.25. With the preset moved away (e15, e16) the first operation came at 9.67 and 10.00, below every profile with the changed start (10.2 to 14.05): the loss goes with the preset at that place. How it holds the small loads up is open.

*Early dense steps: the sum was right, in part by luck*, 9.1 for 7.7, within 3 to 13. The step at 371.84 came 4.4 earlier relative to the tiles' end, as forecast (363.24, after 4.2 of gain before the stage), but by other parts. The hole at 363.52 fell from 4.88 to 3.21 us, 1.7 and not 2.5, and is not half as long; the one at 341.25, which was to stay, fell from 7.86 to 6.73. The step behind it gained 4.7 where 3.3 were put (16.52 to 11.80). That gain does not come from the engines' lists: with the old lists the step took 12.2 with split loads (e8), 12.5 with small ones and 11.6 with half of the scatters (e11).

*Later dense steps: the step that failed.* "So the pair goes at TensorE's pace with half a microsecond to spare" held for the engines: with half of the scatters the pair takes 23.15, and no engine is waited for. What failed is the next one, the loads: it weighed what stands in SyncE's queue and took each transfer's duration as given, and it put 11.5 a step with no wait for `xg`. The late rows were issued 22 us ahead of their reader, more than the 19 that it allowed for the next ones, and still came late. The changed kernel waits 5.4 and pays 2.7 by the clock, 8.1 of the 8.8 us. The second term that failed is the chain: it took the yo gain (3.0, measured 2.4) and left the scatters' landing as it was, which rose from 5.7 to 10.8 in this profile (5.5 to 11.2 in the others). Both go when half of the scatters go: that gives 104.0, 2 us below the forecast of 106.1. For the chain the loads matter less: with small ones (e1) the landing was still 7.8.

A third part of the 12.3 was mis-sized on the other side. Part of what the kernel before lost in the nine steps (1.79 us for `xg`, the chain's wait) was from the same crowding; with half of the scatters it takes 113.0, not 118.4. So the pure reordering is worth 9.0 in the nine steps (113.0 against 104.0), not 12.3.

Without the crowding the whole forecast is too high as well. With half of the scatters in both kernels the spans differ by 16.6 us, where 25.3 were forecast: -1.4 at the start, 8.3 in attention, 4.9 in the dense steps 0 to 6 (7.7 forecast, for the 3.3 of step 6 went with the scatters), 9.0 in the nine, and -4.2 from step 16 on.

How much the scatters took of the gain depends on the job. The table of the result compares one profile of each kernel. By kernel times the change was worth 11.4 us in the first job and 15.6, 17.6 and 22.7 in the three later ones, because the kernel before was slower there (977.0, 987.8 and 989.4 against 961.4, 970.2 and 966.7), and in e11's job it gained as much with all scatters as with half. That the scatters make the loads late, in both orders, is shown; that they take more from the new order is shown for the nine steps of these profiles (16.4 against 5.4 us), not for the kernel's time.

*Rival 2* (0.27) is what came: `xg` late, here at 402.67, 452.93 and 479.19, and 961.4 at the upper end of its 950 to 962. It had the waits at 1 to 4 us on top of a slower pair; its mechanism, a share of 0.93 that fills up, was too mild: about the same volume took more engine time (0.96 x 120.4 is 115.6 us for 13.9 MB, where 0.84 x 118.4 was 99.4 for 13.4), nearly all of it on GpSimd's queue. The product was not waited for, so the slower pair that this rival also had did not come. *Rival 4* fell: a double step at full pace takes 11.35 us in both, so the last group's new place costs it nothing. The give-back, 1.6 for 1.2 here, was nearer 3 in most profiles: from step 16 to the end the later ones of the changed kernel took 464.9 to 465.5 us, those of the order before 461.3 to 462.5.

Left open: why the same 64 scatters cost a kernel more on one chip or run than another (the nine steps of the changed kernel took 117.3 to 125.5 us in four profiles), where the kernel before lost its further 4 to 17 us in the later jobs, and by what the scatters hold the others up, their writes or their issue.

## What to carry to other kernels

A share of the transfer engines is not a volume that can be divided by a new time: ask which packets are in it. Before a list of compute work is tightened, look for small indirect writes in the same stretch, and price the chain behind them by their landing. The test is cheap: halve the small writes and look at how long the large loads beside them take. Do it to the kernel before too, with both whole kernels profiled in the same job: without that, what was crowded before the change is booked as a loss of the change.

## What was not expected of the hardware

Twenty-five scatters less, each of 128 rows of 8 bytes, took the landing of a 1.4 MB load from 15.2 to 7.2 us and the engine time of all SyncE's transfers from 78.6 to 42.5 us. One table preset of 71 KB in such rows stretched one tile from 6.85 to 15.67 us. And TensorE's wait of 4.31 us was followed by a step at a granted clock of 0.80, 2.7 us longer than its like.
